# Routing in three batches instead of two, a new order of the drain, and the short k-tiles of two chunks in two row tiles

### Which function is being tuned?

```python
h = tok(x)                              # 128 images, 64 patches of 2352 pixels -> 128 channels, + class token, * pos_embed
h = h + mamba(layernorm(h))             # in_proj, conv of 3 taps, silu, selective scan (8 states) over 65 tokens, out_proj
# mixture of 6 experts, top 1, on n = layernorm(h) without gamma:
probs = softmax(n @ w_gating);  gate1 = max(probs);  idx1 = argmax(probs)
gate1 = gate1 / (gate1 + second + 1e-9)
h = h + gate1 * (gelu((layernorm(n) * gamma) @ w1[idx1]) @ w2[idx1])     # 128 -> 512 -> 128
```

### What was edited?

The batches are (0, 32), (32, 52), (52, 65) instead of (0, 40), (40, 65), with 11, 21 and 38 blocks to be had after each (15 and 38 before). `dA` has two buffers, the rows' ring 14 entries instead of 10, the normalised rows 4 instead of 2. `xe` and the normalised rows move from the image buffer to that of the token weights. Routing is cut into more pieces (`route_mask`, `route_ranks`, `route_gate`, `route_slots`, `route_list`); GpSimd starts to scatter after the slots, ahead of the list of blocks. The per-expert prefix is summed ahead of the matmul of the ranks, so that the rank comes out of PSUM whole.

The short k-tiles of chunks c and c + 1 (c even) are both loaded ahead, into partitions 0 to 47 and 64 to 111, and multiplied one after the other at the end of chunk c, into both banks:

```diff
-BATCH = [(0, 40), (40, NT)]
+BATCH = [(0, 32), (32, 52), (52, NT)]
-NU, NW, NY = 10, 3, 6
+NU, NW, NY, NN = 14, 3, 6, 4
...
-        ring_rem = sb("ring_rem", [KR, 2, CW])
+        ring_rem = sb("ring_rem", [128, 2, CW])
-        dA = sb("dA", [128, NS * FW])
+        dA = sb("dA", [128, 2, NS * FW])
...
 # TensorE, tok_ktile
-                    pe.wait_ge(s_rem[c % 2], 16 * (c // 2 + 1))
-                    pe.matmul(psT[c % 2][:, :], wt_rem[:, :], ring_rem[:, c % 2, :], start=False, stop=True).then_inc(s_ring_used, 1)
+                elif c % 2 == 0:
+                    p = c // 2
+                    if c == 0:
+                        pe.wait_ge(s_wrem, 32)
+                    else:
+                        pe.wait_ge(s_h, c)
+                    pe.wait_ge(s_rem[p % 2], 32 * (p // 2 + 1))
+                    for i in range(2):
+                        r = slice(CH * i, CH * i + KR)
+                        m = pe.matmul(psT[i][:, :], wt_rem[r, :], ring_rem[r, p % 2, :], start=(i == 1), stop=(i == 0))
+                    m.then_inc(s_ring_used, 1)
...
 # ScalarE, decay
-                if k >= 1:
-                    act.wait_ge(s_scan, k)
+                if k >= 2:
+                    act.wait_ge(s_scan, k - 1)
...
 # SyncE, after the last chunk's matmuls
+            def batch_there(b):
+                sp.wait_ge(s_route, b + 1)
+                if b == LAST:
+                    for e in range(E):
+                        row = sp.value_load(tail_of[0:1, e:e + 1], min_val=0, max_val=E * RB * XR - XR)
+                        sp.dma_start(xsd[ds(row, XR), :].rearrange("(t p) d -> p t d", t=2), pad[:, :, :]).then_inc(s_pad, 16)
+                    sp.wait_ge(s_pad, 16 * (E + 1))
+                sp.wait_ge(s_scat[b], 16 * (BATCH[b][1] - BATCH[b][0]))
...
+            for a in range(NW, NXT):
+                if a + 1 in BASE:
+                    batch_there(BASE.index(a + 1))
+                if NXB[0] <= a + 1 < NXT:
+                    load_rows(a + 1)
                 load_weights(a)
...
 # VectorE, the drain
+            residual(G - 3)
+            inputs(G - 2)
+            route_mask(1)
+            softplus(G - 1)
             norm_rows(0)
-            residual(G - 3)
+            norm_rows(1)
+            scan(G - 2)
+            norm_rows(2)
+            route_ranks(1)
+            route_gate(1)
+            norm_rows(3)
+            route_slots(1)
...
 # GpSimd
-            pool.wait_ge(s_route, 1)
-            for t in range(*BATCH[0]):
-                scatter(0, t)
-            late_rows = list(range(*BATCH[1]))
+            for b in range(LAST):
+                pool.wait_ge(s_slots, b + 1)
+                for t in range(*BATCH[b]):
+                    scatter(b, t)
+            late_rows = list(range(*BATCH[LAST]))
             for a in range(NXT):
-                if a == 6:
-                    pool.wait_ge(s_route, 2)
-                if a >= 6:
-                    for t in late_rows[(a - 6) * 6:(a - 5) * 6]:
-                        scatter(1, t)
                 store(a)
+                if a == 10:
+                    pool.wait_ge(s_slots, LAST + 1)
+                if 10 <= a < 13:
+                    for t in late_rows[(a - 10) * 5:(a - 9) * 5]:
+                        scatter(LAST, t)
```

More of the change, by code:

```diff
@@ L42 @@
 DUMMY = E * RB
[L44 to L47, removed]
+SURE = [(t1 * 128 - E * (XR - 1) + XR - 1) // XR for t0, t1 in BATCH[:LAST]] + [(B * L + E * (XR - 1)) // XR]
+BASE = [0] + SURE[:LAST]
+NXB = [n - b for n, b in zip(SURE, BASE)]
+NXT = SURE[LAST]
 NX = max(NXB)
-NU, NW, NY = 10, 3, 6
+NU, NW, NY, NN = 14, 3, 6, 4
 EPS = 1e-5
@@ L140, in tower @@
         MT = max(t1 - t0 for t0, t1 in BATCH)
-        rt = sb("rt", [128, 7, MT * E])
-        gt = sb("gt", [128, 11, MT])
+        rt = sb("rt", [128, 5, MT * E])
+        pf = sb("pf", [128, E, MT + 1])
+        full = sb("full", [128, E, RB])
+        gt = sb("gt", [128, 10, MT])
         slot = sb("slot", [128, NT], I32)
         tiles = sb("tiles", [128, 4, E])
-        cnt = sb("cnt", [128, 2, E])
-        first = sb("first", [128, E])
-        taken = sb("taken", [128, E + 1])
+        cnt = sb("cnt", [128, LAST + 2, E])
+        first = sb("first", [128, LAST + 2, E])
+        taken = sb("taken", [128, LAST + 2, E + 1])
         step = sb("step", [128, E])
@@ L194, in tower @@
         s_const_a = sem("s_const_a")
-        s_wt = [sem(f"s_wt{i}") for i in range(SLOTS + 1)]
+        s_wt = [sem(f"s_wt{i}") for i in range(SLOTS)]
+        s_wrem = sem("s_wrem")
         s_slot = [sem(f"s_slot{i}") for i in range(SLOTS)]
@@ L250, in tower @@
         s_rank_out = sem("s_rank_out")
+        s_slots = sem("s_slots")
         s_route = sem("s_route")
-        s_scat = [sem(f"s_scat{b}") for b in range(2)]
+        s_scat = [sem(f"s_scat{b}") for b in range(LAST + 1)]
         s_xs = [sem(f"s_xs{i}") for i in range(NU)]
@@ L333, in _ @@
             load_rem(0)
+            load_rem(1)
             for c in range(PERIODS):
-                if c + 1 < G:
-                    load_rem(c + 1)
+                if c % 2 == 0 and c + 2 < G:
+                    load_rem(c + 2)
+                    load_rem(c + 3)
                 for s in range(SLOTS):
@@ L353, in _ @@
                         load_weights(a)
[L355 to L370, removed]
+                    for a in range(NW, NXB[0]):
+                        load_rows(a)
+            for a in range(NW, NXT):
[3 more added lines that the diff above has]
+                    load_rows(a + 1)
                 load_weights(a)
@@ L488, in ranks @@
             def ranks(b, rows_done):
-                w = (BATCH[b][1] - BATCH[b][0]) * E
+                nt = BATCH[b][1] - BATCH[b][0]
+                w = nt * E
                 pe.wait_ge(s_mask, b + 1)
-                pe.wait_ge(s_hrow, 2 * rows_done)
-                pe.matmul(psO[:, 0:w], tri, rt[:, 0, 0:w], start=True, stop=True)
-                pe.matmul(psO[:, 256:256 + w], ones_sq, rt[:, 0, 0:w], start=True, stop=True).then_inc(s_rank, 1)
+                pe.wait_ge(s_hrow, 2 * rows_done + (b == LAST))
+                pe.matmul(psO[:, 0:w], tri, rt[:, 0, 0:w], start=True, stop=False)
+                pe.matmul(psO[:, 0:w], ones_sq, pf[:, :, 0:nt].rearrange("p e t -> p t e"), start=False, stop=True)
+                pe.matmul(psO[:, 256:256 + E], ones_sq, pf[:, :, nt], start=True, stop=True).then_inc(s_rank, 1)
             def expert_step(a):
@@ L557, in _ @@
             out_proj(G - 3)
+            rows(G - 3)
             project(G - 1)
             expert_step(0)
-            rows(G - 3)
-            for a in range(1, 4):
+            ranks(1, G - 2)
+            for a in range(1, 6):
                 expert_step(a)
             out_proj(G - 2)
-            expert_step(4)
+            expert_step(6)
             rows(G - 2)
-            expert_step(5)
-            expert_step(6)
+            for a in range(7, 10):
+                expert_step(a)
             out_proj(G - 1)
-            expert_step(7)
+            expert_step(10)
             rows(G - 1)
             class_out()
-            expert_step(8)
+            expert_step(11)
             class_row()
[L574 to L577, removed]
+            for a in range(12, 14):
+                expert_step(a)
+            ranks(2, G)
+            for a in range(14, NXT + 3):
                 expert_step(a)
@@ L583, in _ @@
                 act.dma_start(wt[:, SK * t:SK * t + SK, :], w_main[:, SK * t:SK * t + SK, :]).then_inc(s_wt[t], 16)
-            act.dma_start(wt_rem[:, :], w_rem).then_inc(s_wt[SLOTS], 16)
+            for r in (0, CH):
+                act.dma_start(wt_rem[r:r + KR, :], w_rem).then_inc(s_wrem, 16)
             act.dma_start(par2[:, :], late).then_inc(s_const_a, 16)
@@ L725, in _ @@
             log_exp_tables()
+            copy_rows(G - 3)
             bc_and_z(G - 1)
-            expert_step(0)
-            copy_rows(G - 3)
+            route_exp(1)
             decay(G - 1)
             gelu_tables()
-            for a in range(1, 4):
+            for a in range(0, 6):
                 expert_step(a)
             class_columns(G - 2)
-            expert_step(4)
+            expert_step(6)
             copy_rows(G - 2)
-            expert_step(5)
-            expert_step(6)
+            for a in range(7, 10):
+                expert_step(a)
             class_columns(G - 1)
-            expert_step(7)
+            expert_step(10)
             copy_rows(G - 1)
-            expert_step(8)
+            expert_step(11)
             act.wait_ge(s_tr, 2 * G + 1)
             nc.scalar.activation(hrow[:, NT - 1, 0:IW], psR[:, 0:IW], ACT.Copy).then_inc(s_hrow, 1)
-            expert_step(9)
+            expert_step(12)
             log_exp_tables()
-            route_rstd(1, G + 1)
-            route_exp(1)
+            route_rstd(2, G + 1)
+            route_exp(2)
             gelu_tables()
-            for a in range(10, NXT + 2):
```

(88 more changed lines are left out.)

166 lines of the change are left out of this document (67 added, 99 removed).

### What did one profiled run look like?

One profiled execution on the slowest core, in us unless ns is written; L12 is line 12 of the kernel. 1 busy time (PEld: TensorE's weight loads), 2 busy tenths in 40 slices (PEclk: granted clock), 3 DMA queues, 4 the chain that ended last, 5 costly groups with the idle time before them and its releaser, 6 DMA issues.

```text
span 652.3 us, 7067 instructions
## 1 busy us (share of the span) xinstructions
PE 539.6 (83%) x1951; PEld 301.8 (46%) x1951; DVE 385.6 (59%) x786; ACT 252.4 (39%) x490; POOL 157.4 (24%) x145
## 2 busy tenths in 40 slices
PE   6899989999999999999938994439869009999991
PEld 2443334444344444444413441328657008888880
DVE  1124888898788888889897985487563003222220
ACT  0134443554444445355422455044344003444440
POOL 0000000000000000000006887005416763455543
PEclk9999999999999999999987996559979658999996
DMA  8969999999999999999995875475436316776740
GB/s 338 382 187 261 294 327 267 292 343 292 272 316 328 248 321 323 272 288 339 297 281 172 228 222 141 136 173 151 137 91 186 86 60 180 201 208 197 203 122 0
DMA packets 47270, 149.41 MB, mean 229 GB/s; under 512 B 7072, under 2 KB 20051, under 8 KB 45184
## 3 DMA queue, kind: packets, MB, share of 16 engines
q1 hardware_dynamic: 41648, 138.37, 70.8%
q0 software_dynamic: 4512, 8.87, 4.0%
q10 hardware_dynamic: 1072, 1.73, 0.8%
HBM read 138.56 MB, written 11.10 MB: 229 GB/s over the span
## 4 chain that ended last, share of the span: by engine, by line
PE 44%; DMA 22%; POOL 14%; issue 8%; DVE 5%; DVEq 2%; SPq 2%; ACT 2%; ACTq 1%; POOLq 0%
PE ps L386 18%; DMA ring<-x_main 14%; POOL expert_scratch L1135 11%; PE ps_up L510 8%; PE ps L522 8%; DMA bc_scratch<-bcs 4%; DVEq L755 2%; DMA par<-late 2%; POOL tokens_out L1143 2%; PE ps L451 1%; PE ps L463 1%; PE ps L394 1%; PE ps_up L430 1%; DVE dB L864 1%; PE ps L450 1%
## 5 line engine op out<-in xcount | busy, mean ns | idle before, releaser
L386 PE MATMUL ps<-ring,wt 128*128 128x512 f32 x576 | 272.7, 610 | 11.0 <-DMA ring<-x_main 10.9
L1135 POOL DMA_INDIRECT expert_scratch<-hrow,slot x65 | 76.9, 1183 | 378.9 <-DVE block_of L1035 344.3
L386 PEld LDWEIGHTS ps<-ring,wt 128*128 128x128 f32 x576 | 104.0, 192 | 138.2 <-issue 119.0
L1143 POOL DMA_INDIRECT tokens_out<-ys,ring x76 | 80.3, 1056 | 107.2 <-DVE ys L1061 89.2
L510 PE MATMUL ps_up<-ring 128*128 128x256 f32 x304 | 78.3, 404 | 10.3 <-ACT ring L691 10.3
L522 PE MATMUL ps<-ring 128*128 128x256 f32 x304 | 72.9, 383 | 0.3 <-ACT wt L698 0.3
L864 DVE TENSOR_TENSOR_SCAN dB<-dA,dB 128x2080 f32<-128x2080 f32 x16 | 71.9, 4492 | 1.5
L1061 DVE SCALAR_TENSOR_TENSOR ys<-ps,ring 128x128 f32<-128x128 f32 x76 | 23.0, 345 | 78.7 <-PE ps L533 78.4
L651 ACT ACTIVATE dA<-delta,acol 128x256 f32<-128x256 f32 x128 | 52.8, 495 | 39.1 <-DVE delta L876 29.0
L510 PEld LDWEIGHTS ps_up<-ring 128*128 128x128 f32 x304 | 59.0, 205 | 17.9 <-issue 10.5
L522 PEld LDWEIGHTS ps<-ring 128*128 128x128 f32 x304 | 58.9, 194 | 9.0 <-issue 0.6
(11 more groups left out here) (169 smaller groups left out, 489.2 us busy)
## 6 DMA issues: line engine op xcount, KB each, us to landing
ring<-x_main SPq DMA_DIRECT2D x96, 768.0 KB, 12.6
bcr<-bc_scratch SPq DMA_DIRECT2D x32, 1040.0 KB, 11.2
ring<-w SPq DMA_DIRECT2D x76, 256.0 KB, 3.0
ring<-expert_scratch SPq DMA_DIRECT2D x38, 138.0 KB, 2.7
ring_rem<-x_rem SPq DMA_DIRECT2D x16, 96.0 KB, 15.1
tokens_out<-ys,ring POOLq DMA_INDIRECT x76, 3.0
wt<-w_main ACTq DMA_DIRECT2D x6, 192.0 KB, 9.7
expert_scratch<-hrow,slot POOLq DMA_INDIRECT x65, 5.4
```

The costliest lines, as they stand in the source:

```text
L386: m = pe.matmul(psT[c % 2][:, :], wt[:, t, :], ring[:, t // SK, (t % SK) * CW:(t % SK + 1) * CW], start=(t == 0), stop=False)
L1135: nc.gpsimd.indirect_dma_start(out=xsd, out_offset=bass.IndirectOffsetOnAxis(ap=slot[:, t:t + 1], axis=0), in_=hrow[:, t, :], in_offset=No ...
L1143: nc.gpsimd.indirect_dma_start(out=out.rearrange("b l d -> (b l) d"), out_offset=bass.IndirectOffsetOnAxis(ap=x[:, O_TK:O_TK + 1].bitcast( ...
```

### How long did it take before?

| what | value |
|---|---|
| time, median of three | 655.9 us |
| profiled execution, its own time / its span | 654.57 / 652.3 us |
| PE, DVE, ACT, POOL busy | 539.6, 385.6, 252.4, 157.4 us |
| 60 to 360 us: PE busy, DMA share | 282.44 of 300 us, 0.97 and 0.93 |
| 415 to 485 us: PE busy, granted clock | 49.30 of 70 us, 0.82 |
| 485 to 540 us: PE busy, granted clock | 20.25 of 55 us, 0.72 |
| 540 to 640 us: PE busy, granted clock | 97.55 of 100 us, 0.98 |
| 640 to 652.3 us: PE busy | 0 of 12.3 us |

### What did the forecast say?

Two TensorE holes bound the kernel: waits of 10.81 and 10.32 us after the last token matmul, then 34.17 us for the last 25 tiles. Gains of 30 + 24 = 54 to 60, taken as 58, gave 598 us, range 582 to 616.

### Did it help?

The kernel now needs 6.2% less time.

| | before | after |
|---|---|---|
| median of four runs | 656.11 us (654.85 to 656.38) | 614.75 us (611.17 to 618.95) |
| profiled execution, own time / span | 654.57 / 652.3 us | 611.17 / 609.2 us |
| PE, POOL busy | 539.6, 157.4 us | 537.4, 160.2 us |

The ratio is 0.9376, 95% interval 0.9314 to 0.9437: 41.4 us less by the medians. The runs of the changed kernel lie further apart than those of before, and the profiled one is the fastest of its four, so single microseconds of its trace are not to be taken for the median's. TensorE's busy time is the same within 2.2 us; what went is waiting.

The account below looks back on a forecast made before the run.

Parts of the forecast that it names:

- The early start: After the last token matmul: first batch scattered a chunk earlier; tenth block's up-projection near 453 against 482.61, gaining 30 us.
- the steady stream of blocks: Start of the expert blocks on TensorE: should begin near 412 instead of 434.5 us.
- gave time back for routing, scans and output sums on VectorE: Between the first blocks: VectorE's routing, two scans and two output sums give back some of the early start, unsized.
- The middle scatters as the way to the other side: 20 middle scatters delay every store, blocks stall 33 us and the last batch waits 34 us: 659 us; slower 0.04.
- A second dA as a cause of the early start: Before the first expert block: a second dA lets decays, held 10.18 us, run before the scan; no separate gain given.
- 5 us for the short k-tiles: Token matmuls: eight pairs side by side save at most 9 us, part lost to image load waits, so 5 us counted.
- The last hole shrinking from 34 to about 10 us: TensorE's wait for the last batch's scatters: 21 blocks ahead instead of 15, 13 tiles left; 34 us shrinks to about 10.
- 30 + 24 = 54 to 60: Sum of the early start's 30 us, with the short k-tiles' 5 in it, and the last hole's 24 us.
- 58: Total gain in us that the prediction took from its sum of 54 to 60, giving 598 us.
- the scatters of the last batch end near 494 us: GpSimd's scatters of the 13 tiles left for the last batch should end near 494 us.

### Why it came out at 614.75 us

**The main cause is that the rows of the experts are there earlier, by the smaller batches.** Moving only the first cut from 32 back to 40 tiles costs 30.7 us (645.45 us): the first rows are issued at 422.37 instead of 381.87 us. That is its price in the new order of the drain, with an 18.23 us wait for weights that stand behind the last chunk's broadcast in SyncE's program; the kernel before, with 40 tiles too, issued its first rows at 412.00 us. Going from there back to two batches costs 23.2 us more (668.63 us), with TensorE waiting 34.89 us for the last 25 tiles; that run also normalises rows five blocks ahead instead of six and routes the last batch a block earlier. The rest of the change, with the old batches, is 12.5 us slower than the kernel before (668.63 against 656.11 us): the first 40 scatters start at 359.49 instead of 344.73 us, the last 25 at 512.94 instead of 492.09. Which part of the rest does that, no run isolates. 30.7 + 23.2 - 12.5 gives the 41.4 us, as the three steps lead from one kernel to the other; in another order they would be cut otherwise.

**The early start: foreseen, and right in size, in part by luck.** The prediction had the steady stream of blocks begin near 412 us, by a first batch scattered a chunk earlier, and the tenth up-projection near 453 us instead of 482.61. The 434.5 us that it set against 412 are the second block's up-projection, which came at 410.30 us; the tenth came at 455.08. Of the 27.5 us at the tenth, 10.2 were there when the last chunk's matmuls ended, 392.33 to 382.14 us, and count because SyncE issues the first rows as soon as the images are through. What brought these 10.2 us stays open: with the short k-tiles one after the other that point came at 387.71 us, with one dA buffer at 385.50, and no run takes the pairing itself back. Between the second block and the tenth the prediction gave time back for routing, scans and output sums on VectorE. Of the 13.7 us over the pace of 3.89 us a block that were lost there, 9.5 went in one stop that it had not named: VectorE stood before the rows of block 11, the first of the middle batch, ahead of the last chunk's output sum.

**The middle scatters as the way to the other side: not borne out.** The prediction feared that they would delay every store until the blocks stood still for 33 us. The first store did come only at 444.42 us, behind all of them, but the stop for block 11's rows, 13.3 us between two up-projections, is the only long one there.

**A second dA as a cause of the early start: small at most.** With one dA the decays wait 7.39 us for the scan again and the first up-projection comes 9.6 us later, 3.4 of them there already when the last chunk's matmuls ended, and yet the kernel takes 615.16 us. That the hold of 10.18 us in the trace of before was real did not make it a price: part of it is taken up by later waits (the one behind the middle batch fell from 7.02 to 4.78 us), and what is left lies inside the spread of the runs.

**5 us for the short k-tiles: neither shown nor excluded.** Put one after the other they take 15.8 instead of 9.0 us of TensorE, and the kernel 615.8 us, with a ratio to the kernel before of 0.9401 (0.9339 to 0.9462) against 0.9376 (0.9314 to 0.9437). The Trainium skill, "TensorEngine Tiling (Array Packing)", Theoretical Speedup, gives up to 2 times for contractions of 64 rows or fewer. The trace agrees for the pair itself: two short k-tiles of 48 rows in 1.13 us, where one took 1.12. The time does not show it.

**The last hole shrinking from 34 to about 10 us: right for the hole, wrong for the sum.** The wait fell from 34.17 to 8.49 us, 25.7 us. But from the tenth up-projection to that of block 21 (counted from 0, the first block of the last batch) only 16.2 us were gained (86.6 to 70.4 us), where the prediction added 24. The step that failed is the sum, "30 + 24 = 54 to 60": the stop for the last routing, with its two table loads, lay ahead of the tenth block in the kernel before (472.28 to 482.61 us, 6.4 us over the pace) and lies behind it now (469.90 to 478.96 us, 5.2 us over the pace). The first stretch was credited with its going, the second was not charged with its coming. That stop is 5.2 of the 9.5 us by which 16.2 falls short of 25.7; the rest lies in smaller ones, 1.7 of it ahead of block 17. Taking 58 from a sum that began at 54 widened the miss, to 16.6 us: 7.8 in this stretch, 4 in the rounding up, 2.5 in the early start, and some 2 because the profiled execution lies below the median. The Trainium skill, "ScalarE: Activation LUTs", What ACT_TABLE_LOAD costs, has a load at about 1.28 us whichever set it brings; the trace agrees, 1.28 us for both. TensorE's wait at that stop ended with VectorE's prefix sums for the ranks; what the loads add to it no run isolates.

**Why 8.5 us of the hole stayed.** The prediction had the scatters of the last batch end near 494 us; the last began at 511.23. VectorE waited until 488.58 us for rows of block 17 before it read ranks that were ready at about 478.7 us. With ranks and slots ahead of that wait alone the kernel took 612.09 us, 2.7 us less and inside the spread: the last scatter began at 504.42 us, but SyncE was at six padding transfers from 504.29 to 510.84 us, and the rows were issued at 513.45 instead of 514.42 us. With these transfers spread out as well it took 606.91 us, clear of the changed kernel.

### What carries over to other kernels?

Where work is released in batches, the size of the first batch sets when the consumer starts and the size of the last how long it stands at the end; count both in the producer's own instructions (here 1.26 us a tile on GpSimd at the end, 1.6 to 1.7 us while the images load) and against the work already in hand. Before adding the gains of two stretches, follow each wait that vanishes from one and see whether it has moved into the other. An engine that takes its program in order passes a wait on to everything behind it: a prefetch of six blocks held the last chunk's output sum (TensorE waited 7.02 us), and with 40 tiles in the first batch the last chunk's broadcast held the weights of block 3 in SyncE's queue (18.23 us).

### What was not expected of the hardware?

Short k-tiles of 48 rows issued one after the other in the same rows of TensorE took 15.8 us for eight pairs, against 18.0 us for sixteen issued singly between other matmuls. In the changed kernel the up-projections that follow TensorE's thin stretches, those of blocks 0, 1, 13 and 20, took 3.62 to 3.75 us instead of 1.89. The granted clock was 0.62 from 382 to 405 us, where TensorE was busy 11.26 of 23 us. It was 0.50, the level of 1.2 GHz, from 518.9 to 522.7 us, in block 20's up-projection after 8.49 us of waiting, and 1.00, that of 2.4 GHz, from 540 to 590 us, where TensorE was busy throughout. So the first up-projection after such a hole takes nearly twice its time, and the hole costs that much more. The four runs of the changed kernel spread over 7.8 us, and four of the kernel before over 1.5; seven more of the latter spread over 6.9 us (653.75 to 660.6), so the wider spread is not shown to be the change's.
